# Self-attention with full 128-row tiles, heads scored in pairs and masks over 448 columns

## The diff under test

Tiles that had 2 to 64 rows or columns are widened with zeros to 128: the maxima (`mst`, `mT`) and `select`, the coefficients (`cs`, `cT`) and `spread`, and the block probabilities (`pcs`, `pcT`), whose two transposes become one and whose two products with VW become one of 256 columns with VW in two diagonal halves. To fill both halves, the projection of the block values is computed twice. Scores and maxima go by pairs of heads, with the two products that fill 64 partitions each at the pair's end. The columns of both masks are put in another order, so that the block without a mask lies at an end and the mask product leaves it out. Spare tiles in front of and behind x and the context are dropped as well.

```diff
@@ -1145,7 +1145,8 @@
     OLD, WIN, SINK = range(3)
 
     KBLOCKS = ((0, 128, 0, 0, 0, 1), (128, 64, 128, 64, 1, 1), (192, 64, 192, 128, 2, 1),
-               (256, 192, 64, 0, 0, 0), (448, 64, 192, 128, 2, 0))
+               (256, 64, 192, 128, 2, 0), (320, 192, 64, 0, 0, 0))
+    QMASKED, KMASKED = slice(64, 512), slice(0, 448)
 
     def __init__(self, k):
         self.k = k
...
@@ -1177,7 +1178,7 @@
         self.kcg = sb("a_kcg", [P, 2, 32], F16)
         self.CT = sb("a_CT", [P, 512], F32)
         self.vcT = sb("a_vcT", [P, 4, H, NB], F32)
-        self.VW = sb("a_VW", [H * NB, 2, P], F32)
+        self.VW = sb("a_VW", [2 * H * NB, 2, 2, P], F32)
         self.EX = sb("a_EX", [P, 2 * H * (NB + 1) + 2 * H * 3], F32)
         self.cz = self.EX[:, 0:2 * H * (NB + 1)].rearrange("p (g n) -> p g n", n=NB + 1)
         self.gz = self.EX[:, 2 * H * (NB + 1):].rearrange("p (g n) -> p g n", n=3)
...
@@ -1188,17 +1189,18 @@
         self.gcl = sb("a_gcl", [P, 2 * H], F32)
         self.gate = sb("a_gate", [P, 2, 3, 2 * H], F32)
         self.pcs = sb("a_pcs", [P, 2, 2 * H, NB], F32)
-        self.pcT = sb("a_pcT", [H * NB, k.S], F32)
+        self.pcT = sb("a_pcT", [2 * H * NB, P], F32)
         self.mneg = sb("a_mneg", [P, 2, 4, 2, 2], F32)
         self.mcl = sb("a_mcl", [P, 2, 4, 2, 2], F32)
-        self.mst = sb("a_mst", [P, 2, H, 2, 2], F16)
-        self.mT = sb("a_mT", [4 * H, 2, k.S], F16)
+        self.mst_all = sb("a_mst", [P, 2, P], F16)
+        self.mst = self.mst_all[:, :, 0:4 * H].rearrange("p s (h w a) -> p s h w a", w=2, a=2)
+        self.mT = sb("a_mT", [P, 2, k.S], F16)
         self.nm = sb("a_nm", [P, 2, 3, 2, H], F32)
         self.E32 = sb("a_E32", [P, self.EB, 512], F32)
         self.OT = sb("a_OT", [P, 2, 4, 512], F32)
         self.LT = sb("a_LT", [P, 512], F32)
-        self.cs = sb("a_cs", [P, 2, 32], F16)
-        self.cT = sb("a_cT", [32, k.S], F16)
+        self.cs = sb("a_cs", [P, 2, P], F16)
+        self.cT = sb("a_cT", [P, k.S], F16)
         self.n12 = sb("a_n12", [P, 2, 2 * H], F32)
         self.dx = sb("a_dx", [P, 4, 2 * H], F32)
         self.ea = sb("a_ea", [P, 4, 2 * H], F32)
...
@@ -1254,8 +1256,8 @@
         self.Q_ps = S("Q_ps", 2)
         self.Q_ready = [S(f"Q_ready{s}", 1) for s in range(2)]
         self.x_done = S("x_done", 1, 2)
-        self.s_ready = S("s_ready", H)
-        self.max_done = S("max_done", H, 2)
+        self.s_ready = S("s_ready", H // 2)
+        self.max_done = S("max_done", H // 2, 1)
         self.m_ready = S("m_ready", 2)
         self.m_ps = S("m_ps", 2)
         self.mT_ready = S("mT_ready", 2)
...
@@ -1502,13 +1504,17 @@
         pe.wait_ge(self.vcT_ready.sem, self.vcT_ready.value(n, 1))
         pe.wait_ge(self.ex_ready.sem, self.ex_ready.value(n, 1))
         for c in range(4):
-            pe.matmul(self.Y[0:self.H * self.NB, 0:P], self.vcT[:, c, :, :].rearrange("p h n -> p (h n)"),
-                      self.k.Weff[:, c, :], start=(c == 0), stop=(c == 3))
+            for s in range(2):
+                pe.matmul(self.Y[s * 64:(s + 1) * 64, 0:P], self.vcT[:, c, :, :].rearrange("p h n -> p (h n)"),
+                          self.k.Weff[:, c, :], start=(c == 0), stop=(c == 3), skip_group_check=True)
 
     def act_project(self, act, b, par):
 
         act.wait_ge(self.pcT_ps.sem, self.pcT_ps.value(b, 1))
-        act.copy(self.VW[:, par, :], self.Y[0:self.H * self.NB, 0:P]).then_inc(self.VW_ready.sem, 1)
+        for s in range(2):
+            rows = slice(s * self.H * self.NB, (s + 1) * self.H * self.NB)
+            last = act.copy(self.VW[rows, par, s, :], self.Y[rows, 0:P])
+        last.then_inc(self.VW_ready.sem, 1)
         self.act_blocks(act, b)
 
     def act_early(self, act, n, what):
...
@@ -1586,55 +1592,58 @@
         self.pool_norms(pool, n, self.msk_ready, slice(self.H, self.H + 1))
 
 
-    def pe_scores(self, pe, b, par, h):
-        k, D = self.k, self.D
-        if h == 0:
+    def pe_scores(self, pe, b, par, p):
+
+        k = self.k
+        if p == 0:
             pe.wait_ge(self.K_ready.sem, self.K_ready.value(b, 1))
             pe.wait_ge(self.Q_ready[1].sem, self.Q_ready[1].value(b, 1))
-        pe.wait_ge(self.max_done.sem, self.max_done.value(b, h - 1))
-        S, Q, K = self.s_bank(h), self.QT[:, par, h, :], self.KT[:, par, 0, :]
-        pe.matmul(S, k.identB[:, :], k.maskq_a[:, :], start=True, stop=False)
-        mm = lambda out, q, keys, stop=False: pe.matmul(out, Q[:, q], K[:, keys], start=False, stop=stop)
-        mm(S[:, 0:128], slice(0, 128), slice(0, 128))
-        mm(S[0:64, 128:256], slice(128, 192), slice(64, 192))
-        mm(S[64:128, 128:256], slice(192, 256), slice(128, 256))
-        mm(S[:, 256:320], slice(0, 128), slice(0, 64))
-        mm(S[:, 320:512], slice(128, 256), slice(0, 192), True).then_inc(self.s_ready.sem, 1)
-
-    def dve_max(self, dve, b, h):
-        dve.wait_ge(self.s_ready.sem, self.s_ready.value(b, h + 1))
-        S, m = self.s_bank(h), self.mneg[:, h // 4, h % 4]
-        dve.tensor_reduce(m[:, self.WIN, :], S[:, 0:256].rearrange("p (s c) -> p s c", s=2), AX.X, ALU.max,
+        pe.wait_ge(self.max_done.sem, self.max_done.value(b, p))
+        K, at = self.KT[:, par, 0, :], self.QMASKED
+        for h in (2 * p, 2 * p + 1):
+            S, Q = self.s_bank(h), self.QT[:, par, h, :]
+            pe.matmul(S[:, at], k.identB[:, :], k.maskq_a[:, at], start=True, stop=False, skip_group_check=True)
+            for out, q, keys in (((256, 384), 0, (0, 128)), ((192, 256), 0, (0, 64)), ((0, 192), P, (0, 192))):
+                pe.matmul(S[:, slice(*out)], Q[:, q:q + P], K[:, slice(*keys)], start=False, stop=True,
+                          skip_group_check=True)
+        for h in (2 * p, 2 * p + 1):
+            S, Q = self.s_bank(h), self.QT[:, par, h, :]
+            for rows, q, k0 in ((slice(0, 64), 128, 64), (slice(64, 128), 192, 128)):
+                last = pe.matmul(S[rows, 384:512], Q[:, q:q + 64], K[:, k0:k0 + P], start=False, stop=True,
+                                 skip_group_check=True)
+        last.then_inc(self.s_ready.sem, 1)
+
+    def dve_max(self, dve, b, p):
+        dve.wait_ge(self.s_ready.sem, self.s_ready.value(b, p + 1))
+        S, m = self.k.ps[:, 0:2, :], self.mneg[:, p // 2, 2 * (p % 2):2 * (p % 2) + 2]
+        dve.tensor_reduce(m[:, :, self.WIN, :], S[:, :, 256:512].rearrange("p h (s c) -> p h s c", s=2), AX.X, ALU.max,
                           negate=True)
-        dve.tensor_reduce(m[:, self.OLD, 0:1], S[:, 256:320], AX.X, ALU.max, negate=True)
-        dve.tensor_reduce(m[:, self.OLD, 1:2], S[:, 320:512], AX.X, ALU.max, negate=True)\
+        dve.tensor_reduce(m[:, :, self.OLD, 0], S[:, :, 192:256], AX.X, ALU.max, negate=True)
+        dve.tensor_reduce(m[:, :, self.OLD, 1], S[:, :, 0:192], AX.X, ALU.max, negate=True)\
             .then_inc(self.max_done.sem, 1)
 
     def dve_shift(self, dve, b, par, u):
 
-        dve.wait_ge(self.max_done.sem, self.max_done.value(b, 4 * u + 4))
+        dve.wait_ge(self.max_done.sem, self.max_done.value(b, 2 * u + 2))
         st, hs = self.shift_steps, slice(4 * u, 4 * u + 4)
         st.start(b * 2 + u)
         st.done(dve.tensor_scalar(self.mcl[:, u], self.mneg[:, u], CLAMP, -CLAMP, ALU.min, ALU.max))
         m = lambda a: self.mst[:, :, hs, :, a].rearrange("p s h w -> p h w s")
         st.done(dve.tensor_copy(m(0), self.mcl[:, u]))
         st.done(dve.tensor_tensor(m(1), self.mcl[:, u], m(0), ALU.subtract))
-        for w in (self.OLD, self.WIN):
-            last = dve.tensor_tensor(self.nm[:, par, w, :, hs], self.mst[:, :, hs, w, 0], self.mst[:, :, hs, w, 1],
-                                     ALU.add)
-        last.then_inc(self.m_ready.sem, 1)
+        parts = lambda a: self.mst[:, :, hs, :, a].rearrange("p s h w -> p w s h")
+        dve.tensor_tensor(self.nm[:, par, 0:2, :, hs], parts(0), parts(1), ALU.add).then_inc(self.m_ready.sem, 1)
 
     def pe_shift(self, pe, b, u):
         k = self.k
         pe.wait_ge(self.m_ready.sem, self.m_ready.value(b, u + 1))
         for s in range(2):
-            last = pe.transpose(self.s_bank(1)[0:4 * self.H].bitcast(F16)[:, s * P:(s + 1) * P],
-                                self.mst[:, s, :, :, :].rearrange("p h w a -> p (h w a)"), k.ident16[:, :])
+            last = pe.transpose(self.s_bank(1).bitcast(F16)[:, s * P:(s + 1) * P], self.mst_all[:, s, :], k.ident16[:, :])
         last.then_inc(self.m_ps.sem, 1)
 
     def dve_shifted(self, dve, b, u):
         dve.wait_ge(self.m_ps.sem, self.m_ps.value(b, u + 1))
-        dve.tensor_copy(self.mT[:, u, :], self.s_bank(1)[0:4 * self.H].bitcast(F16)[:, 0:2 * P])\
+        dve.tensor_copy(self.mT[:, u, :], self.s_bank(1).bitcast(F16)[:, 0:2 * P])\
             .then_inc(self.mT_ready.sem, 1)
 
 
...
@@ -1644,16 +1653,16 @@
             pe.wait_ge(self.mT_ready.sem, self.mT_ready.value(b, h // 4 + 1))
         pe.wait_ge(self.exp_done.sem, self.exp_done.value(b, h - 1))
         T = self.t_bank(h)
```

(88 more changed lines are left out.)

## The computation

```python
def attn(h, w_qc, w_qup, w_k, w_v, g_qnorm, g_knorm, w_gate, b_gate, sink_logit, w_out_group, w_out):
    # b, t = 16, 256; H = 8 heads of D = 64; CR = 32; WINDOW = 64; GROUPS = 2
    q = (h @ w_qc @ w_qup).reshape(b, t, H, D).transpose(0, 2, 1, 3)
    q = _rmsnorm(_apply_partial_rope(q, cos, sin), g_qnorm)
    k = _rmsnorm(_apply_partial_rope(h @ w_k, cos, sin), g_knorm)   # one key head for all query heads
    v = h @ w_v
    kc = k.reshape(b, nb, CR, D).mean(2)                            # nb = 8 blocks of 32 keys
    vc = v.reshape(b, nb, CR, D).mean(2)
    sc_raw = einsum('bhqd,bnd->bhqn', q, kc) * scale
    pc = softmax(concatenate([where(safe, sc_raw, NEG), sink], -1))
    comp_out = einsum('bhqn,bnd->bhqd', pc[..., :nb], vc)
    comp_out = where(any_blk, comp_out, 0.0)
    scores_full = einsum('bhqd,bkd->bhqk', q, k) * scale
    ps = softmax(where(tok_sel, scores_full, NEG))                  # causal, blocks selected by score
    sel_out = einsum('bhqk,bkd->bhqd', ps, v)
    pw = softmax(concatenate([where(sw, scores_full, NEG), sink], -1))   # causal window of 64
    sw_out = einsum('bhqk,bkd->bhqd', pw[..., :t], v)
    g = sigmoid(q @ w_gate + b_gate)
    g = g / clip(g.sum(-1, keepdims=True), 1e-06)
    mixed = g[..., 0:1] * comp_out + g[..., 1:2] * sel_out + g[..., 2:3] * sw_out
    x = mixed.transpose(0, 2, 1, 3).reshape(b, t, GROUPS, H // GROUPS * D)
    y = einsum('btgf,gfi->btgi', x, w_out_group).reshape(b, t, GROUPS * INTER)
    return y @ w_out
...
x = x + attn(_layernorm(x), ...)
x = x + xattn(_layernorm(x), ctx_1024, ...)
x = x + ffn(_layernorm(x), ...)
```

## Where the time went without the edit

| what | value |
| --- | --- |
| time, median of 3 runs | 1308.38 us (1308.36 to 1308.97) |
| span of the profiled execution | 1305.9 us |
| TensorE products busy | 1098.9 us, 84% of the span |
| TensorE weight loads busy | 769.2 us, 59% |
| VectorE busy | 907.5 us, 69% |
| ScalarE busy | 561.2 us, 43% |
| GpSimd busy | 307.8 us, 24% |
| the chain that ended last | 67% TensorE, 21% VectorE |
| start of the same product (L1505) in two sequences one after the other | 206.25 us and 240.47 us |

### One profiled run, no edit

The page is one execution under the profiler, slowest core; times in us unless marked ns, Lnnn a source line. Parts: engine busy times, 40 slices in busy tenths (PEclk is TensorE's granted clock), DMA queues, the critical chain, the costliest instruction groups (busy, mean ns, idle before and its releaser), DMA issues.

```text
span 1305.9 us, 34060 instructions
## 1 busy us (share of the span) xinstructions
PE 1098.9 (84%) x13381; PEld 769.2 (59%) x13461; DVE 907.5 (69%) x3443; ACT 561.2 (43%) x1269; POOL 307.8 (24%) x406
## 2 busy tenths in 40 slices
PE   2689999999999999997688888888888888289992
PEld 1356666666666666665355555555555555179992
DVE  4678888888878788864477777767777776334444
ACT  1244444444444444421255444445455443155550
POOL 6311111111111111200100131221303031535562
PEclk8589999999999999998598888888888887589996
DMA  4000000000000002997000000000000000022225
GB/s 115 1 2 10 2 10 2 10 2 10 2 10 2 10 2 72 213 201 132 5 2 2 2 18 2 18 12 8 18 2 18 2 18 2 31 72 80 77 67 194
DMA packets 61243, 47.47 MB, mean 36 GB/s; under 512 B 6317, under 2 KB 55376, under 8 KB 60576
## 3 DMA queue, kind: packets, MB, share of 16 engines
q1 hardware_dynamic: 56496, 36.71, 13.1%
q0 software_dynamic: 4592, 8.60, 2.0%
HBM read 17.57 MB, written 28.64 MB: 35 GB/s over the span
## 4 chain that ended last, share of the span: by engine, by line
PE 67%; DVE 21%; issue 4%; ACT 3%; POOL 2%; SPq 2%; DMA 2%; POOLq 0%; DVEq 0%; ACTq 0%
PE ps L1674 5%; PE ps L380 5%; PE ps L1597 4%; DVE x_mneg L779 4%; PE ps L769 4%; PE ps L687 3%; PE ps L1650 3%; PE ps L850 3%; DVE x_mneg L778 3%; PE ps L1652 3%; PE ps L1803 3%; PE ps L1686 3%; PE ps L1655 2%; PE ps L819 2%; PE ps L1442 2%
## 5 line engine op out<-in xcount | busy, mean ns | idle before, releaser
L839 ACT ACTIVATE x_E<-ps 128x512 f32<-128x512 f32 x256 | 152.5, 608 | 73.8 <-PE ps L819 71.7
L778 DVE TENSOR_REDUCE x_mneg<-ps 128x1 f32<-128x192 f32 x256 | 90.0, 352 | 101.1 <-PE ps L763 100.0
L769 PE MATMUL ps<-x_QM,x_KT 32*128 32x256 f16 (+2 forms) x768 | 108.0, 251 | 23.5 <-DVE x_QM L804 12.3
L779 DVE TENSOR_REDUCE x_mneg<-ps 128x1 f32<-128x320 f32 x256 | 122.7, 479 | 0.0
L1663 ACT ACTIVATE a_E<-ps 128x512 f32<-128x512 f32 x128 | 77.2, 603 | 78.3 <-PE ps L1655 78.3
L769 PE MATMUL ps<-x_KT,x_QT 24*128 24x192 f16 (+1 forms) x512 | 109.0, 296 | 0.8 <-issue 0.8
L1693 ACT COPY a_OT<-ps 128x448 f32<-128x448 f32 x65 | 34.6, 532 | 149.3 <-PE ps L1674 149.3
L1573 POOL TENSOR_TENSOR a_rope<-a_qraw,rope_sb 128x144 f32<-128x144 f32 x32 | 15.9, 496 | 340.1 <-ACT a_sq L1529 340.1
L769 PEld LDWEIGHTS ps<-x_QM,x_KT 32*128 32x128 f16 x768 | 55.0, 96 | 64.6 <-DVE x_QM L804 21.0
L480 POOL DMA_INDIRECT expert_rows<-f_ost,f_idu x78 | 76.7, 983 | 66.2 <-DVE f_ost L449 53.1
L1597 PE MATMUL ps<-a_KT,a_QT 128*64 128x128 f16 (+3 forms) x640 | 79.7, 233 | 2.1 <-issue 0.5
(11 more groups left out here) (364 smaller groups left out, 2843.3 us busy)
## 6 DMA issues: line engine op xcount, KB each, us to landing
sorted_rows<-pad_row SPq DMA_DIRECT2D x8, 2080.0 KB, 28.4
f_xs<-sorted_rows SPq DMA_DIRECT2D x39, 130.0 KB, 2.3
f_y<-expert_rows SPq DMA_DIRECT2D x4, 1024.0 KB, 6.9
ffn_raw<-in_L_ffn_W_dram SPq DMA_DIRECT2D x8, 256.0 KB, 2.7
out_dram<-f_y SPq DMA_DIRECT2D x8, 256.0 KB, 5.2
expert_rows<-f_ost,f_idu POOLq DMA_INDIRECT x78
sorted_rows<-r_rows,r_posu POOLq DMA_INDIRECT x64, 2.3
ctx_all<-in_ctx_dram SPq DMA_DIRECT2D x1, 512.0 KB, 6.8
```

Source lines behind the costliest of these rows:

```text
L769: pe.matmul(out, weights, moving, start=start, stop=False, skip_group_check=True)
L778: dve.tensor_reduce(m[:, 0:1], S[:, 0:192], AX.X, ALU.max, negate=True)
L779: dve.tensor_reduce(m[:, 1:2], S[:, 192:512], AX.X, ALU.max, negate=True)\
L839: act.activation(self.E32[:, u % 2, h % 4, :], self.t_bank(h), ACT.Exp).then_inc(self.exp_done.sem, 1)
```

## Timing with the edit

Run time went down by 4.8%.

The changed kernel takes 1245.76 us (1244.14 to 1246.47), the kernel before 1308.68 us beside it: ratio 0.9516, 95% interval 0.9502 to 0.9529, 62.9 us less. The range of 1243 to 1281 us held it, by 2.8 us at its lower end; the forecast of 1261 was 15 us too high.

A forecast was written before the change was run, and what follows sets the result against it. TensorE was taken to set the pace in self-attention, at 34.2 us for each of 16 sequences. Savings of 3.6 us a sequence, 58 us in all, less a fifth given back, left 47 us: 1261 us, range 1243 to 1281.

The forecast's parts named there:

- A step to another tile size, and one back, costs about 0.10 us each: Key products of each self-attention head on TensorE: 128 rows throughout save 0.2 us a head, 1.6 us a sequence.
- The pair saves 0.18 us: Query scores: two heads together step to 64 columns and back once, saving 0.18 us for each of 4 pairs, 0.7 a sequence.
- The sum is 3.6 us a sequence, a fifth is given back: All TensorE savings in self-attention: 3.6 us a sequence, 58 us in all, less a fifth because VectorE is close: 47 us.
- The forecast of 47 us: Predicted gain of the whole kernel: 58 us from TensorE's savings in self-attention, with a fifth taken as given back.
- The way to a slower time: Pair's scores wait for the previous pair's maxima, 1 us four times a sequence, and steps do not shrink: 1320 us; slower 0.03.
- 0.3 us for the VW product: The pc times VW product, two of 64 rows at 0.41 us each, becomes one of about 0.5: 0.3 us saved.
- the small tiles: Smaller tiles of coefficient, maximum and spread products, and one transpose less: perhaps 0.6 us at 0.10 a step, partly inside waits.

## Afterwards

### Why the prediction was right in its direction and its range, and short by a quarter

**The main cause of the outcome is TensorE's steps between stationary tiles of different sizes, which cost 0.1 us each and were taken out.** With the maxima and the select table on 128 rows as the only change, the kernel went from 1308.87 to 1280.33 us; with scores and maxima in pairs as the only change, to 1292.19; with both, 47 of the 62.9 us were there. The second cause is TensorE's clock: of the 4.17 us that a sequence lost in the mean, 3.00 came at full clock and 1.17 from falls of the clock to 1.2 GHz that did not happen any more, some 16 us in all. The 128-row tiles' own 28.5 us are of both kinds, some 18 us of steps and 11 of clock, since sequences with a fall went from 9 to 3.

**"A step to another tile size, and one back, costs about 0.10 us each": right.** The prediction read it from equal numbers of columns taking 0.32 us beside a 32-row product and 0.22 elsewhere, and put it at 0.2 us a head, 1.6 a sequence. With these tiles on 128 rows as the only change, the same groups started 0.22 us apart; but a sequence at full clock became 1.26 us shorter, not 1.6. The Trainium skill, "TensorEngine Tiling (Array Packing)", Key Properties, says that "Mode switching requires drain". By that rule, each change of tile size empties TensorE, and the trace agrees as far as it shows a cost at each change: 0.32 us became 0.22 when the sizes were made equal.

**"The pair saves 0.18 us": the mechanism right, the term a little small.** With the pairs alone a pair took 1.10 us against 1.34 for two single heads, 0.24 less.

**"The sum is 3.6 us a sequence, a fifth is given back": right.** At full clock a sequence went from 32.87 to 29.87 us, 3.00 less; the prediction had 47 us over 16 sequences, 2.9 each. The reason given was right as well: VectorE, busy 27.35 of 30.00 us, now sets the pace, and its 27.2 us of work a sequence are the 27 that the prediction gave it. When its maxima were taken head by head again, with the scores on TensorE unchanged, it was busy 0.97 us longer, a sequence grew by as much, from 29.87 to 30.84 us, and the kernel by 13.9 us. The 128-row tiles gave 28.5 us alone but cost only 14.3 when removed from the changed kernel: the falls of the clock, some 11 us, did not come back, and of the 1.46 us a sequence that TensorE had more to do, 0.94 were paid, the rest going into its waits for VectorE.

**The step that failed is one that the prediction left out: the clock.** The prediction took 34.2 us as the length of a sequence. That was the length of one in which the granted clock fell to 1.2 GHz for 3 to 4 us; sequences without a fall took 32.87 us. The mean was 34.04, so the falls cost 1.17 us a sequence, some 16 us over 14 sequences. The sign stood in the stretch that the prediction rested on: a granted clock of 0.96 with TensorE busy for 114.79 of 120 us. The changed kernel has none of these falls between 82 and 546 us. The part is separate from the steps: two useless products a sequence, in a place where TensorE waited 0.27 to 0.45 us for the coefficients, took the falls away and made the old kernel 17.6 us shorter. The Trainium skill, "TensorE: Matmul & The Clock Gate", Part 1, puts it as "the default state is throttled, and activity releases the throttle". The run with the extra products agrees: the clock went from 0.96 to 1.00. The forecast of 47 us and these 16 make 63, against 62.9 measured. That the stated range of 1243 to 1281 us still held the 1245.76 measured is luck in part: nothing in it was meant for the clock.

**The way to a slower time did not occur.** It had the pair's scores wait 1 us four times a sequence for the maxima of the pair before. In the changed kernel these waits come to 3.7 us in 8 cases over 420 us:

```profile
PE ps L1641 <- DVE a_nm L1635: 11.0, 15, 1.0
PE ps L1605 <- DVE a_mneg L1622: 3.7, 8, 0.5
```

These are rows of the changed kernel's waits from 100 to 520 us (us in total, times, longest). The longer one, of the maxima's transpose for VectorE's splitting of them, is TensorE waiting for the engine that now sets the pace.

**What stays open.** Some 14 us at full clock, 0.95 a sequence, come from the shorter masks, the coefficients, the block probabilities and the VW product together, which were not tried one by one. In the traces the masks became some 0.4 us shorter a sequence, and the stretch of the VW products and those around them went from 2.91 to 2.27 us. The prediction had 0.3 us for the VW product and had put the steps around it with the small tiles. What the coefficients gave is not shown. And it is not settled why the falls went away in the changed kernel: it still idles, 0.71 us before the maxima's transpose in nearly every sequence and once 0.96, and its clock stayed at 1.00 there. TensorE idles longer in one piece there than in any of the 14 sequences of the kernel before, so the length of a wait alone does not tell whether the clock falls.

### What to carry to other kernels

Compare the same number of columns beside products of other tile sizes: a difference from start to start is the price of the step, and it is removed by padding with zeros or by grouping products of one size. Before a sum is made per iteration, look for iterations of different lengths and for a granted clock below 1.00 on a busy TensorE; a short wait can cost several times its own length (here, filling waits of 0.27 to 0.45 us took away falls that cost 1.3 us each). Where two engines are close, count what the other one allows: here VectorE had taken over by the time that TensorE had lost 3 us a sequence.

### What the runs showed that was not expected

- Two extra products a sequence, about 0.43 us of TensorE's time, shortened a kernel bound by TensorE from 1310.93 to 1293.37 us, since the granted clock stayed at 2.4 GHz instead of falling to 1.2 GHz for 3 to 7 us in 9 of 14 sequences.
- Products with 32 rows took as long as those with 128 (0.39 us for the select group on 32 rows, 0.38 and 0.39 on 128), so four times the rows cost nothing.
- The projection of the block values, made twice over with the two results in different halves of the columns, took no longer: 1.02 us from its first product to the next group before, and 1.03 after:

```profile
222.79 1.09 PE L1508 MATMUL ps<-Weff,a_vcT 128*64 128x128 f32 x16
223.82 0.33 PE L1770 MATMUL ps<-identF,a_pcs 128*128 128x128 f32 x1
```
